# A four-layer graph kernel: edge rows kept in slot order behind the node tables

## The edit

The tables x1, x3 and x4 get 25,088 more rows behind the node rows, one for each edge slot. `second`, `attend` and `round0` store their edge results there in slot order with a plain DMA from SyncE, in place of the four scatters by GpSimd. `h1` gets two more columns: a node's own index, or, for a node that receives edges, the index of the row of its last and its first slot. `second`, which gathers h1 by source anyway, copies these two columns into the map `map_src`, and later phases gather sources with it.

Receiver rows are no longer gathered after `first`. In `scores` the receiver's logits, which `second` now computes, are spread over its slots by a scan that runs backwards, so the phase walks the quads backwards. `round0` also walks backwards, its results end up on each receiver's first slot, and `round1` walks forwards. Rows that don't end a receiver's run are stored as zeros, and a gated scan of the transposed rows fills a run with its one row. `round0` counts a receiver's edges with a scan of its own. The 26 edge features are padded with zeros to 128 partitions. The core of the diff:

```diff
+def fetch_kept(pool, rows, table, column, n, here):
+
+    for u in range(QUAD):
+        pool.indirect_dma_start(out=rows[:, u, :], out_offset=None, in_=table,
+                                in_offset=bass.IndirectOffsetOnAxis(ap=column(QUAD * n + u), axis=0)).then_inc(here, 16)
 
...
+            dve.tensor_scalar(g.valid_last[:, :], goes_on[:, :], -1.0, 1.0, ALU.mult, ALU.add)
+            dve.tensor_scalar(g.valid_first[:, :], came_on[:, :], -1.0, 1.0, ALU.mult, ALU.add)
...
+                dve.tensor_scalar(h[n % 4][:, :, P:], g.node_cols[:, :, :], float(n * GROUP), None, ALU.add)
+                dve.tensor_copy(h[n % 4][:, :, 0:P], in_tiles(ps_t[n % 4])).then_inc(h_done, 1)
+                if n == 16:
...
+                    dve.tensor_tensor(g.slot_cols[:, :, 1], g.slot_cols[:, :, 1], ps_c[:, 0:g.tiles], ALU.subtract).then_inc(firsts_done, 1)
...
-                    act.copy(flat3(rows[k % 2]), ps_d[:, :]).then_inc(rows_done, 1)
+                    act.copy(rows[k % 2][:, :, P:], g.slot_cols[:, k * QUAD:(k + 1) * QUAD, :])
+                    act.copy(rows[k % 2][:, :, 0:P], in_tiles(ps_d)).then_inc(rows_done, 1)
...
+                    sp.wait_ge(rows_done, k + 1)
+                    sp.dma_start(slot_rows(g.x1, k, g.kept), rows[k % 2][:, :, :]).then_inc(rows_stored[k % 2], 16)
+                if (k := edge_at(h, 5)) is not None:
+                    sp.wait_ge(rowsT_done, k + 1)
+                    sp.dma_start(g.x1_dstT[:, slots(k)], rowsT[k % 2][:, :]).then_inc(rowsT_stored[k % 2], 16)
+                if (k := edge_at(h, 6)) is not None:
+                    sp.wait_ge(logit_done, k + 1)
+                    sp.dma_start(g.dst_logits[:, slots(k)], dst_logit[k % 2][:, :]).then_inc(logit_stored[k % 2], 16)
...
+                    need(pool, mapped, k - 2)
                     fetch(pool, at_src[k % 3], g.h1, g.of_src, k, src_rows[k % 3])
...
-                if 0 <= (m := k - 4) < edges:
-                    pool.wait_ge(rows_done, m + 1)
-                    spread(pool, g.x1, rows[m % 2], g.of_goal, m, g.nodes, scattered[m % 2])
...
+                    pe.wait_ge(rows_done, k + 1)
+                    need(pe, logit_done, k)
+                    turn_tiles(pe, ps_x, rows[k % 2], g.ident).then_inc(rows_turned, 1)
+                if (k := edge_at(h, 5)) is not None:
+                    pe.wait_ge(rowsT_done, k + 1)
+                    pe.matmul(ps_x[:, :], g.att_dst[:, :], rowsT[k % 2][:, :], start=True, stop=True).then_inc(l_summed, 1)
...
+                    act.copy(rowsT[k % 2][:, :], ps_x[:, :]).then_inc(rowsT_done, 1)
...
+                    dve.wait_ge(l_summed, k + 1)
+                    reusable(dve, logit_stored, k)
+                    dve.scalar_tensor_tensor(dst_logit[k % 2][:, :], goes_on[k % 2][:, :], 1.0, ps_x[0:2 * HEADS, :], ALU.subtract, ALU.mult
...
+                    dve.tensor_copy(g.map_src[:, k * QUAD:(k + 1) * QUAD, :], at_src[k % 3][:, :, P:]).then_inc(mapped, 1)
...
-                    sp.dma_start(slot_rows(g.x1_dst, k), at_dst[k % 3][:, :, :]).then_inc(rows_stored[k % 3], 16)
...
+                    sp.dma_start(ends[k % 3][:, :], g.dst_logits[:, slots(back(k))]).then_inc(ends_here[k % 3], 16)
...
                 need(pool, src_turned, k - 2)
-                fetch(pool, at_src[k % 3], g.x1, g.of_src, k, src_rows[k % 3])
-                need(pool, dst_turned, k - 2)
-                reusable(pool, rows_stored, k)
-                fetch(pool, at_dst[k % 3], g.x1, g.of_dst, k, dst_rows[k % 3])
+                fetch_kept(pool, at_src[k % 3], g.x1, lambda c: g.map_src[:, c, 0:1], back(k), src_rows[k % 3])
...
-                    turn_tiles(pe, ps_d, at_dst[k % 3], g.ident).then_inc(dst_turned, 1)
                 if (k := edge_at(h, 1)) is not None:
                     pe.wait_ge(srcT_done, k + 1)
-                    pe.wait_ge(dstT_done, k + 1)
                     need(pe, logit_done, k)
-                    pe.matmul(ps_l[:, :], g.att_src[:, :], srcT[k % 3][:, :], start=True, stop=False)
-                    pe.matmul(ps_l[:, :], g.att_dst[:, :], dstT[k % 3][:, :], start=False, stop=True).then_inc(l_summed, 1)
+                    pe.matmul(ps_l[:, :], g.att_src[:, :], srcT[k % 3][:, :], start=True, stop=True).then_inc(l_summed, 1)
...
-                    act.copy(logit[k % 3][:, :], ps_l[:, :]).then_inc(logit_done, 1)
...
-                    need(dve, l_summed, k - 2)
-                    reusable(dve, dstT_stored, k)
-                    dve.tensor_copy(dstT[k % 3][:, :], ps_d[:, :]).then_inc(dstT_done, 1)
+                    landed(dve, goes_here, k)
+                    landed(dve, ends_here, k)
+                    need(dve, logit_done, k - 2)
+                    need(dve, ends_spread, k)
+                    first = spread_ends[(k - 1) % 3][:, 0:1] if k else 0.0
+                    dve.tensor_tensor_scan(spread_ends[k % 3][:, ::-1], goes_on[k % 3][:, ::-1], ends[k % 3][:, ::-1], first,
+                                           ALU.mult, ALU.add).then_inc(ends_spread, 1)
+                if (k := edge_at(h, 2)) is not None:
+                    dve.wait_ge(l_summed, k + 1)
+                    dve.wait_ge(ends_spread, k + 1)
+                    reusable(dve, logit_stored, k)
+                    dve.tensor_tensor(logit[k % 3][:, :], ps_l[0:2 * HEADS, :], spread_ends[k % 3][:, :], ALU.subtract).then_inc(logit_done, 1)
                 if ok(n := h - 3):
...
                     need(sp, summed1, k - 1)
                     sp.dma_start(eT[k % 2][:, :], g.edge_sums[:, slots(k)]).then_inc(eT_here[k % 2], 16)
-
-        @block.gpsimd
-        def _(pool):
-            for h in range(-4, halves):
                 if (k := at(h, 9)) is not None:
-                    pool.wait_ge(rows_done, k + 1)
-                    spread(pool, g.x3, rows[k % 2], g.of_goal, k, g.nodes, scattered[k % 2])
-            all_landed(pool, scattered, edges, 64)
...
                     dve.tensor_tensor(x2[k % 2][:, :, :], v2[k % 2][:, :, :], per_node(dev.scale(h, 0)), ALU.mult).then_inc(x2_done, 1)
                 if (k := at(h, 9)) is not None:
-                    reusable(dve, scattered, k, 64)
-                    dve.tensor_tensor(rows[k % 2][:, :, :], v3[k % 2][:, :, :], per_node(dev.scale(h, 1)), ALU.mult).then_inc(rows_done, 1)
+                    need(dve, rows_done, k - 1)
+                    dve.tensor_tensor(ending[k % 2][:, :], dev.scale(h, 1), g.valid_last[:, k * QUAD:(k + 1) * QUAD], ALU.mult).then_inc(ending_done, 1)
+                    reusable(dve, stored, k)
+                    dve.wait_ge(ending_done, k + 1)
+                    dve.tensor_tensor(rows[k % 2][:, :, :], v3[k % 2][:, :, :], per_node(ending[k % 2][:, :]), ALU.mult).then_inc(rows_done, 1)
...
+        def place(n):
+
+            return n if last_round else of - 1 - n
+
+        def along(tile):
+
+            return tile[:, :] if last_round else tile[:, ::-1]
+
+        def end_of(tile):
+
+            return tile[:, GROUP - 1:GROUP] if last_round else tile[:, 0:1]
...
+                    need(sp, dst_turned, n - 2)
+                    sp.dma_start(at_dst[n % 3][:, :, :], slot_rows(hv, q, g.kept)).then_inc(dst_rows[n % 3], 16)
                     need(sp, totalled, 2 * (n - 3) + 2)
-                    sp.dma_start(keep[n % 3][:, :], g.keep_row[:, slots(n)].broadcast_to([P, GROUP])).then_inc(keep_here[n % 3], 16)
+                    gate = slots(q) if last_round else slots_after(q)
...
                     need(sp, hid_summed, 2 * (n - 2) + 2)
-                    sp.dma_start(edge[n % 2][:, :], g.of_edge_t[:, slots(n)]).then_inc(edge_here[n % 2], 16)
-                    need(sp, cand_in_done, n - 2)
...
-                        landed(sp, dst_rows, n, 64)
-                        sp.dma_start(slot_rows(g.x3_dst, n), at_dst[n % 3][:, :, :]).then_inc(dst_stored[n % 3], 16)
+                    sp.dma_start(edge[n % 2][0:edge_dim, :], g.of_edge_t[:, slots(q)]).then_inc(edge_here[n % 2], 16)
+                    if last_round:
+                        need(sp, cand_in_done, n - 2)
+                        sp.dma_start(count[n % 3][:, :], g.count_row[:, slots(q)].broadcast_to([P, GROUP])).then_inc(count_here[n % 3], 16)
...
+                    sp.wait_ge(res_done, n + 1)
+                    sp.dma_start(slot_rows(into, place(n), g.kept), res[n % 2][:, :, :]).then_inc(stored[n % 2], 16)
...
-                    if not last_round:
-                        reusable(pool, dst_stored, j)
-                    fetch(pool, at_dst[j % 3], hv, g.of_dst, j, dst_rows[j % 3])
                     need(pool, src_turned, j - 2)
-                    fetch(pool, at_src[j % 3], hv, g.of_src, j, src_rows[j % 3])
+                    fetch_kept(pool, at_src[j % 3], hv, lambda c: g.map_src[:, c, which:which + 1], place(j), src_rows[j % 3])
...
+                if last_round and ok(n := j - 6):
                     pool.wait_ge(res_done, n + 1)
```

(92 more changed lines are left out.)

120 lines of the change are left out of this document (71 added, 49 removed).

## The computation

```python
edge_index = jnp.stack([src, dst])
x = _layernorm(x + _L0_gnn_ref(x, edge_index, ...))          # two mean aggregations of x[src] per dst
x = _layernorm(x + _L1_gnn_ref(x, edge_index, ...))          # attention, 8 heads, softmax per dst with a self loop
x = _layernorm(x + _L2_gnn_ref(x, edge_index, edge_attr_128, ...))   # sum of edge features per dst, three matmuls
x = _layernorm(x + _L3_gnn_ref(x, edge_attr_26, src, dst, ...))      # two gated rounds

# L3, one round t
x = jnp.concatenate([hv[dst], hv[src], he], axis=1)
h1 = jax.nn.relu(x @ mlp_w1[t] + mlp_b1[t])
m = h1 @ mlp_w2[t] + mlp_b2[t]
a = jax.ops.segment_sum(m, dst, num_segments=n_nodes)
gx = a @ gru_wih[t].T + gru_bih[t]
gh = hv @ gru_whh[t].T + gru_bhh[t]
r = jax.nn.sigmoid(gx[:, :h] + gh[:, :h])
z = jax.nn.sigmoid(gx[:, h:2 * h] + gh[:, h:2 * h])
n = jnp.tanh(gx[:, 2 * h:] + r * gh[:, 2 * h:])
hv = (1.0 - z) * n + z * hv
```

## Where the time went without the edit

| slice, us | phase | PE | DVE | ACT | POOL | PE clock |
|---|---|---|---|---|---|---|
| 636 to 764 | first | 118.96 (854) | 112.63 (192) | 64.52 | 99.18 (95) | 1.00 |
| 1400 to 1528 | second | 100.75 (432) | 104.64 (174) | 99.99 | 106.09 (96) | 0.93 |
| 1909 to 2037 | scores | 123.59 (496) | 88.16 (136) | 77.43 | 97.83 (100) | 1.00 |
| 2546 to 2673 | attend | 105.75 (378) | 126.09 (247) | 91.65 | 55.33 (49) | 1.00 |
| 3564 to 3691 | round0 | 124.00 (345) | 70.18 (89) | 35.42 | 97.44 (98) | 1.00 |
| 4582 to 4710 | round1 | 116.83 (332) | 77.96 (110) | 34.68 | 101.82 (97) | 0.96 |

### Profiler output for the unedited kernel

One profiled execution on the slowest core, in us unless ns is written; L12 is line 12 of the kernel. 1 busy time (PEld: TensorE's weight loads), 2 busy tenths in 40 slices (PEclk: granted clock), 3 DMA queues, 4 the chain that ended last, 5 costly groups with the idle time before them and its releaser, 6 DMA issues. The chain is left out here.

```text
span 5091.7 us, 65080 instructions
## 1 busy us (share of the span) xinstructions
PE 4275.0 (84%) x17634; PEld 2489.3 (49%) x17634; DVE 3651.8 (72%) x5878; ACT 2412.4 (47%) x6900; POOL 3238.7 (64%) x3125
## 2 busy tenths in 40 slices
PE   7699999968777799942888688869999978999997
PEld 4477777745555344421555355534444434444443
DVE  4488888878887666746999799966555545666665
ACT  3355555467777556631777666643222222222222
POOL 2577777678888677740444423247777757777775
PEclk9899999989999899976999899989999998999998
DMA  8777777655655477743666345543333323333331
GB/s 285 239 216 226 226 225 223 194 166 170 179 167 176 156 232 235 234 135 106 199 202 199 111 160 174 171 131 106 100 100 100 101 70 95 89 90 94 88 89 55
DMA packets 547157, 803.29 MB, mean 158 GB/s; under 512 B 85597, under 2 KB 241872, under 8 KB 546798
## 3 DMA queue, kind: packets, MB, share of 16 engines
q1 hardware_dynamic: 446743, 602.27, 37.8%
q0 software_dynamic: 96672, 193.59, 12.9%
q10 hardware_dynamic: 3383, 3.27, 0.2%
HBM read 513.56 MB, written 298.95 MB: 160 GB/s over the span
## 5 line engine op out<-in xcount | busy, mean ns | idle before, releaser
L135 POOL DMA_INDIRECT x<-attend_rows,of_goal_s x196 | 219.1, 1118 | 437.6 <-DVE attend_rows L1386 374.8
L127 POOL DMA_INDIRECT round_at_src<-x,of_src_s x392 | 397.7, 1014 | 119.6 <-issue 119.3
L127 POOL DMA_INDIRECT round_at_dst<-x,of_dst_s x392 | 383.8, 979 | 123.9 <-issue 118.5
L1444 POOL TENSOR_TENSOR nodes_rstd<-nodes_shifted,nodes_minus_half 128x4 f32<-128x4 f32 x98 | 135.7, 1385 | 330.3 <-DVE nodes_shifted L1516 330.3
L1690 ACT ACTIVATE round_hid<-round_ps_hid,cols_s 128x512 f32<-128x512 f32 x196 | 134.1, 684 | 312.2 <-PE round_ps_hid L1643 309.9
L1746 DVE TENSOR_TENSOR_SCAN round_total<-round_keep,round_total,round_hid 128x512 f32<-128x512 f32 x192 | 241.8, 1275 | 41.0 <-ACT round_hid L1690 33.6
L135 POOL DMA_INDIRECT out<-round_res,of_goal_s x196 | 236.1, 1205 | 54.5 <-issue 53.3
L127 POOL DMA_INDIRECT first_at_dst<-in_x,of_dst_s x196 | 225.0, 1148 | 59.9 <-issue 59.9
L135 POOL DMA_INDIRECT x<-second_rows,of_goal_s x196 | 220.9, 1127 | 57.9 <-issue 52.1
L135 POOL DMA_INDIRECT x<-round_res,of_goal_s x196 | 198.9, 1015 | 86.3 <-issue 58.9
L127 POOL DMA_INDIRECT second_at_src<-h,of_src_s x196 | 202.1, 1031 | 80.1 <-issue 58.5
(11 more groups left out here) (373 smaller groups left out, 13173.9 us busy)
## 6 DMA issues: line engine op xcount, KB each, us to landing
x<-first_x SPq DMA_DIRECT2D x196, 256.0 KB, 4.0
hidden_xT<-in_xT SPq DMA_DIRECT2D x98, 256.0 KB
h<-hidden_h POOLq DMA_DIRECT2D x98, 256.0 KB, 4.7
first_xT<-in_xT SPq DMA_DIRECT2D x98, 256.0 KB, 3.0
second_x<-x SPq DMA_DIRECT2D x98, 256.0 KB, 3.0
x<-second_x SPq DMA_DIRECT2D x98, 256.0 KB
scores_x_in<-x SPq DMA_DIRECT2D x98, 256.0 KB
x<-scores_x SPq DMA_DIRECT2D x98, 256.0 KB, 3.9
```

The lines of the kernel that those rows point to most:

```text
L127: pool.indirect_dma_start(out=rows[:, u, :], out_offset=None, in_=table, in_offset=bass.IndirectOffsetOnAxis(ap=index[:, QUAD * n + u:QUAD ...
L135: pool.indirect_dma_start(out=table, out_offset=bass.IndirectOffsetOnAxis(ap=goal[:, QUAD * n + u:QUAD * n + u + 1], axis=0), in_=rows[:, ...
L1444: pool.tensor_tensor(rstd[:, n % 3, :], shifted[:, n % 3, :], minus_half[:, :], ALU.pow).then_inc(rstd_done, 1)
```

## On the chip

Faster: a run takes 3.8% less time than it did.

The changed kernel took 4891.89 us, the median of four runs (4887.43 to 4895.14), against 5084.58 us before: a ratio of 0.9619, 95% interval 0.9603 to 0.9636, so 193 us or 3.8% faster. The profiled execution has a span of 4888.8 us.

The account below looks back on a forecast made before the run. The phases are serial, so each was costed by its own limiting engine, per quad of edges. Sum: 5086 - 54 - 54 - 93 - 10 + 8 + 8 = 4891 us, rounded to 4890; range 4800 to 4970 us.

Parts of the forecast that it names:

- Second: forecast 54 us faster: In second, 5.6 us per quad freed by dropping scatters; 12.2 us expected, saving 1.1 x 49 = 54 us.
- The limit before: In second, GpSimd fills 13.3 us per quad with scatters, issue gaps, additions and gathers.
- the next fullest engine, VectorE: In second, VectorE at 10.9 us per quad plus about 0.9 for multiply and map copy; 12.2 us expected.
- the danger, longer quads by 1 us: Second and scores lengthen 1 us per quad, round0 stalls 2, round1 gains half: about 5240 us; chance of slower 0.03.
- Scores: forecast 54 us: In scores, TensorE full at 10.2 us per quad loses about 1.5 us of receiver work; 9.1 us expected, saving 54 us.
- VectorE's added scan: In scores, VectorE gains a scan and rises to 8.3 us per quad.
- Round0: forecast 10 us: In round0, scatters and gathers leave off the path while VectorE gains scan work before the new state; 10 us saved.
- TensorE-bound already: In round0, TensorE is the limit before the change, 124 of 127 us busy, at 15.8 us per quad.
- VectorE's scan in place of a copy and its added scan: In round0, about 0.6 us more plus a 1.27 us count scan, ahead of the new state TensorE waits for.
- Round1: forecast 93 us: In round1, GpSimd fills 17.5 us per quad and loses four gathers, 5.2 us; 1.9 x 49 = 93 us saved.
- the forecast's 15.5: In round1, TensorE becomes the limit at about 15.5 us per quad, as in round0.
- Attend, hidden, first and preparation: Attend, VectorE-bound, loses 8 us to a small multiply; first, hidden and preparation lose about 8 us to extra columns.

## Afterwards

### Why the total was right and four of its terms were not

The kernel went from 5084.58 to 4891.89 us, 193 us faster, against a forecast of 4890. The main cause is that GpSimd issues far fewer indirect DMAs. With the same number put back as gathers that nobody reads, in scores and in the two gated rounds, the kernel took 5260.15 us, 368 us more and slower than before the change. `scores`, `round0` and `round1`, the phases meant here, had gained 296 us together, and `second` had lost 94. Of the 296 us, 67 are the zero-padding of the edge features, and another 64, in scores, came only because TensorE's load fell too. That the total agreed with the forecast was luck: errors of about 150 us in either direction cancelled.

- **Second: forecast 54 us faster, measured 94 us slower (675.0 to 769.1 us).** The limit before was read rightly: GpSimd filled 13.3 us per quad (a quad is 4 x 128 edge slots, 49 in all). The step that failed is that the next fullest engine, VectorE, would then set the pace at 12.2 us. The phase took 15.3 us per quad, with no engine full (TensorE 238 of 300 us, ScalarE 215, VectorE 197, GpSimd 139). TensorE turned the new result rows ahead of the matmuls that VectorE's next step needs, and waited 59 us in 300 for VectorE to make them. With that turn at the end of TensorE's half step, the steps that follow from it moved along and all work kept, the phase took 600.2 us, 11.8 us per quad, and the kernel 4721.46 us. The work was sized well, and its place in the queue was not looked at. The forecast named the danger, longer quads by 1 us, only as a way to end slower; they became 1.9 us longer (94 us over 49).
- **Scores: forecast 54 us, measured 107 us.** TensorE was called full at 97% busy, and GpSimd's load, 8 indirect DMAs at 1.29 us = 10.3 us per quad, was not priced as a limit, though it is the pace that the phase had. With GpSimd relieved, TensorE did the same work in 9.5 us per quad, so about 0.8 us of its busy time was stretch. For the whole gain both had to be lightened. With TensorE's receiver work put back alone the phase took 480.6 us; with GpSimd's gathers put back alone, 542.5 us; with neither, 416.7. VectorE's added scan fitted, at 296 of 300 us. The phase ran at 8.2 us per quad; the forecast had 9.1.
- **Round0: forecast 10 us, measured 75 us.** The step "TensorE-bound already" was wrong, by a narrow margin. Twelve indirect DMAs at 1.30 us are 15.6 us per quad. By the starts of VectorE's `reset_in`, the first eleven quads of the kernel before came 14.9 us apart, and almost all later ones 15.6 (the forecast had 15.8). With the edge matmul on 26 rows again, which is TensorE's old work with GpSimd relieved, they stayed at 14.9 us throughout. So TensorE alone would have held 14.9, and GpSimd held it to 15.6. TensorE showed 290 of 300 us busy with 812 matmul records, and after the change 300 us with 879. That run took 777.7 us for the phase: 31 us of the gain are the padding and 44 us the rest. Of the 44 us, 23 lie between the first and the last of these starts. The other 21 lie in the passage to round1, which took 82.0 us before and 61.3 in that run; what shortened it was not tested by itself. VectorE's scan in place of a copy and its added scan did not delay TensorE by anything that shows.
- **Round1: forecast 93 us, measured 114 us.** GpSimd as the limit was right, and TensorE became the next one. The missing term is the padding, 36 us (761.7 against 725.4 us). Without it the gain is 78 us, below the forecast: TensorE's pace was 15.4 us per quad with the edge matmul on 26 rows, close to the forecast's 15.5, but the 17.5 us before held only in the middle of the phase. Its first seven quads came 15.4 us apart, and the mean was 17.1. So the agreement within 21 us is partly luck as well.
- **Attend, hidden, first and preparation** lost 8.8 and 5.7 us, 8 and 8 forecast. Two phases with no term, soft and nodes with the first steps of round0, gained 4.0 and 11.5 us.

The rule that the fullest engine sets the pace has two traps here. One is a full engine that is only stretched: from before to after in round0 TensorE's matmuls were busy 3% longer (290 to 300 us), its weight loads 14% (125 to 143 us), and its records rose by 8%. The Trainium skill, page "Trainium Kernel Development and Optimization", section "Best Practices", says to judge how near TensorE is to its limit by MFU and by how busy the weight loads are, and not by the matmuls' busy share. The trace agrees on the last: that share moved least, while the weight loads moved more than the work did. The other trap is the order in a queue that is served in turn, which no busy share shows.

### What to carry to other kernels

Price every engine's own stream in each phase before calling one the limit: with instruction counts per us, and for GpSimd the number of indirect DMAs times their spacing (1.29 and 1.30 us here). When work moves to another engine, ask where in each queue it will wait and what stands behind it; here the order of one chain, with a wait ahead of the other matmuls, cost 170 us. Zero-padding a short contraction to 128 rows paid 67 us over two rounds: the matmul had 512 columns either way, and the longer distances around it went.

### What the runs showed of the hardware that was not expected

- **A 26-row matmul among 128-row ones delays its neighbours.** Starts were 0.95 and 1.05 us apart around it and 0.86 us otherwise, and its own weight load and the next matmul's came after 0.76 us of idle time in place of 0.24. In the phase times it is 0.6 to 0.7 us per quad with two such matmuls. The Trainium skill, page "TensorEngine Tiling (Array Packing)", section "Key Properties", says that a change of tiling mode drains TensorE; the spacing fits that, though no run here shows the mode itself. The page "TensorE: Matmul & The Clock Gate" of the Trainium skill, section "Why this matters for your kernels", gives a single matmul with a contraction of 32 the same time as one of 128. In this mix it cost more, and the measurement decides.
- **VectorE and GpSimd slow each other in certain pairs of instructions.** In `second` before, four `scalar_tensor_tensor` of 128 columns took 1.14 us beside a gather and 3.00 us beside GpSimd's addition:

```profile
1400.65 1.14 DVE L878 SCALAR_TENSOR_TENSOR second_v<-second_out,second_dev_rstd,second_extra 128x128 f32<-128x128 f32 x4
...
1405.08 2.50 POOL L757 TENSOR_TENSOR second_extra<-second_x,row 128x512 f32<-128x512 f32 x2
1405.53 3.00 DVE L878 SCALAR_TENSOR_TENSOR second_v<-second_out,second_dev_rstd,second_extra 128x128 f32<-128x128 f32 x4
```

  Their mean was 523 ns before, 348 after the change, when the two no longer met, and 575 with the turn moved. The Trainium skill, page "GPSIMD Engine Reference", section "8. Key points", says that GpSimd shares its SBUF interfaces with VectorE and contends with instructions that have two SBUF inputs; these have two, and the trace agrees. In the other direction, a gather of GpSimd took about twice as long beside a `tensor_tensor` of VectorE with both inputs in SBUF. The changed kernel, in `second`:

```profile
1410.15 0.94 POOL L132 DMA_INDIRECT second_at_src<-h,of_src_s  x1 [0.30 <-issue]
1411.21 0.68 DVE L952 TENSOR_TENSOR second_rows<-second_v,second_dev_rstd 128x512 f32<-128x512 f32 x1
1411.40 1.92 POOL L132 DMA_INDIRECT second_at_src<-h,of_src_s  x1 [0.31 <-DVE second_v L946]
1411.81 0.68 DVE L955 TENSOR_TENSOR second_x<-second_v,second_dev_rstd 128x512 f32<-128x512 f32 x1
1413.62 0.94 POOL L132 DMA_INDIRECT second_at_src<-h,of_src_s  x1 [0.30 <-issue]
```

  From 1100 to 1760 us, the 43 gathers that overlapped such an instruction by more than 0.1 us took 1.86 us on average, the 125 others 0.95. VectorE's busy share does not decide it: gathers in `second` took 1175 ns with VectorE 197 of 300 us busy, and 1177 ns with the turn moved and VectorE at 298. In `scores` the mean for source rows was 958 ns before, 1438 after (VectorE 296 of 300 us) and 1026 with TensorE's extra work (255 us).
- **TensorE's clock followed its waits.** In `second` the granted clock, a mean between the levels of 1.2 and 2.4 GHz, was 0.93 of the full speed before, 0.89 after with TensorE waiting for VectorE once per quad, and 1.00 once that wait was gone, with more matmuls in the same time. TensorE still waited there for ScalarE's copy, 31 us in 300, and the clock stayed at 1.00.
